# Recurrence of the next batch inside the FFN of the present one, in a kernel whose order is written by hand

## Chip, core and metric
The kernel runs on one core of one Trainium2 chip. The metric is the device time of one execution in microseconds. Matrix products run on PE (TensorE), reductions, scans and elementwise work on DVE (VectorE), exponentials and most copies out of PSUM on ACT (ScalarE), small powers and indirect DMAs on POOL (GpSimd). SP issues the other DMAs.

## What is computed
Three layers in a row over 4 batches of 1024 tokens with 256 channels, with the sum taken after each:

```
h = pool(x)                                     # tanh layer, softmax over one entry, weighted sum
h = h + rwkv(layernorm(h))                      # time mixing (wkv scan), output product, FFN with gate
h = h + sparse(layernorm(h))                    # attention of 16 heads over the 512 tokens with the highest gate
# wkv, per channel over t:
p = max(pp, u + k);  y = (e^(pp-p) aa + e^(u+k-p) v) / (e^(pp-p) bb + e^(u+k-p))
# FFN: x + sigmoid(xr @ Wr) * (relu(xk @ Wk)^2 @ Wv),  256 -> 1024 -> 256
# sparse: keep 512 of 1024 by sigmoid gate, softmax(q k / 4) v, Wo, times gate, added back in place
```

## The kernel before
Each engine has its own queue, filled in the order in which the code calls it, and semaphores join them. There are four laps, one for each batch b, and a tail. `LAPS` gives each lap (b, a, c, n) = (b, b-1, b-2, b+1): a lap runs the FFN of b, the score maxima of a, the rest of the attention of c and the first norm and projections of n. Each engine's `iteration` writes out the order within a lap.

A lap of the kernel before goes so. DVE starts with the recurrence of b (`wkv`, two halves of 128 channels, steps 0 to 17 each, its first operation a scan at L1290, its last the product into KB at L1352), with ACT supplying exponentials (`wkv_exp`, `r_exp`, `wkv_quotient`). Meanwhile PE and ACT do steps 2 to 15 of the attention of c: `key_scores` (L695), `exps` (L1030), `values` (L712). A step is 4 heads against 128 keys; its two exponentials of 128x1024 go to two of four probability buffers (`SLOTS`: two in PR, one in AT, one in SEL). After four steps `heads_out` (L1037) copies the heads. Then PE multiplies by WO (`output`, L584), DVE adds and normalises, and the FFN follows: 16 units (`hidden`, L607, relu and square on ACT at L983 and L985), 4 gate banks (`ffn_gate`, L597), 4 banks of products (`hidden_products`, L619). Into these are put `kept`, `own_values`, `query_key` and `stack` of a, then 32 `query_scores` (L675), each reduced to its maxima by DVE (L1474). `turn_x`, `tanh_layer`, `energies`, `norm` and `project` of n follow. At the end `gates` and `rank` (DVE L1452 to L1463, counts on PE L553 and L555) find the 512 tokens, POOL scatters them to DRAM, and SP loads them as SEL (L364) for the next lap.

PSUM is handed out by two rings in program order: `banks` (three of 512 columns) and `pairs` (two of 1024). A claim waits until the holder that many claims earlier has been emptied. Scores, key scores, q and k, stacks, turned x, tanh and energies all use the two pairs. GROWS, GT and RWIDE share EE with the recurrence's exponential of r.

## Time and profile before
| what | value |
|---|---|
| median of 3 runs | 1047.3 us (1045.87 to 1047.42) |
| profiled execution, its time | 1048.9 us |
| its span, first to last instruction | 1046.7 us |
| busy PE, DVE, ACT, POOL | 801.5, 632.1, 454.8, 107.9 us |
| mean granted PE clock | 0.852 |

The span and the time differ by 2.2 us that lie around the span. A share of busy time is an average over stretches that have different bounds.

### The profile page before, as it was taken

What the parts mean: (1) busy time and instruction counts of PE and PEld (TensorE: products, weight loads), DVE (VectorE), ACT (ScalarE), POOL (GpSimd) and SP (SyncE); (2) the same over time, 40 slices, a digit from 0 to 9 for tenths busy, and PEclk for the clock granted to TensorE, in tenths of its full rate; (3) what the DMA queues carried; (4) which work ended last, traced back from release to release, by engine and by line L of the source; (5) the groups of instructions that cost most, each with busy time, mean ns of one, the idle gap of its engine ahead of it and who ended that gap; (6) DMA issues with size and microseconds to landing.
All of it is one profiled execution on the core that took longest, in us unless ns stands there. A gap on an engine that the chain in (4) does not pass through costs nothing.

```text
span 1046.7 us, 9529 instructions
## 1 busy us (share of the span) xinstructions
PE 801.5 (77%) x3428; PEld 434.2 (41%) x3428; DVE 632.1 (60%) x1098; ACT 454.8 (43%) x575; POOL 107.9 (10%) x103
## 2 busy tenths in 40 slices
PE   4450699970499978966989888768889967896894
PEld 3220476630345636412646545313546453352223
DVE  1688706689755697886735778795726863108511
ACT  2143175243164432496356322694445315741381
POOL 0100001031000010320020010400020003020002
PEclk8585699985699999886999999977989996995588
DMA  8000000011000000100010000000010000010001
GB/s 286 0 0 1 0 1 21 20 51 30 0 1 1 1 23 23 49 13 1 21 21 1 23 1 24 18 3 0 21 21 1 23 23 22 21 21 2 1 4 20
DMA packets 19804, 21.23 MB, mean 20 GB/s; under 512 B 4269, under 2 KB 17319, under 8 KB 19504
## 3 DMA queue, kind: packets, MB, share of 16 engines
q1 hardware_dynamic: 15920, 16.42, 4.9%
q0 software_dynamic: 3840, 4.22, 2.4%
q8 instruction: 28, 0.46, 0.2%
q14 instruction: 16, 0.13, 0.0%
HBM read 11.96 MB, written 10.78 MB: 22 GB/s over the span
## 4 chain that ended last, share of the span: by engine, by line
PE 47%; DVE 27%; ACT 12%; issue 9%; DMA 1%; POOL 1%; SPq 0%; DVEq 0%; POOLq 0%; ACTq 0%
PE PA L607 8%; PE PA L619 8%; PE PA L573 6%; DVE NM L1474 5%; PE PA L584 3%; PE PO L712 3%; PE PA L597 3%; PE PC L743 2%; PE PC L640 2%; PE PC L675 2%; PE PC L695 2%; ACT PR L1030 2%; DVE XN L1324 2%; DVE STATS L1189 2%; PE PC L523 2%
## 5 line engine op out<-in xcount | busy, mean ns | idle before, releaser
L1474 DVE TENSOR_REDUCE NM<-PC 128x2 f32<-128x1024 f32 x128 | 151.3, 1218 | 129.3 <-PE PC L675 129.2
L607 PE MATMUL PA<-MA,WKF 128*128 128x512 f32 x256 | 132.0, 650 | 0.6 <-DVE MA L1392 0.6
L619 PE MATMUL PA<-WVF,VR 128*128 128x256 f32 x512 | 117.1, 385 | 0.0
L619 PEld LDWEIGHTS PA<-WVF,VR 128*128 128x128 f32 x512 | 96.9, 192 | 19.8 <-issue 7.5
L584 PE MATMUL PA<-WO,KB 128*128 128x256 f32 x128 | 36.7, 453 | 85.5 <-DVE KB L1352 85.5
L695 PE MATMUL PC<-QS,KS 64*128 64x512 f32 x256 | 68.9, 570 | 41.2 <-ACT PR L1030 18.9
L675 PE MATMUL PC<-KS,QS 64*128 64x512 f32 x256 | 70.1, 567 | 32.5 <-DVE NM L1474 20.9
L983 ACT ACTIVATE V<-PA 128x512 f32<-128x512 f32 x64 | 38.2, 597 | 90.4 <-PE PA L607 90.3
L422 POOL TENSOR_TENSOR RS<-VE,HALF 128x4 f32<-128x4 f32 x16 | 16.3, 1020 | 590.9 <-DVE VE L1417 348.1
L695 PEld LDWEIGHTS PC<-QS,KS 64*128 64x128 f32 x256 | 26.7, 220 | 116.3 <-ACT PR L1030 54.1
L1030 ACT ACTIVATE PR<-PC 128x1024 f32<-128x1024 f32 x64 | 62.3, 1029 | 27.9 <-PE PC L695 27.8
L607 PEld LDWEIGHTS PA<-MA,WKF 128*128 128x128 f32 x256 | 47.6, 201 | 55.4 <-issue 50.6
L584 PEld LDWEIGHTS PA<-WO,KB 128*128 128x128 f32 x128 | 28.9, 232 | 96.7 <-issue 51.3
L675 PEld LDWEIGHTS PC<-KS,QS 64*128 64x128 f32 x256 | 26.3, 213 | 93.1 <-DVE NM L1474 49.9
L418 POOL TENSOR_TENSOR HOLD<-HALF 128x1 f32<-128x1 f32 x25 | 17.3, 694 | 270.9 <-ACT EE L1046 195.6
L892 ACT ACTIVATE XN<-PA,VEC 128x512 f32<-128x512 f32 x32 | 23.7, 777 | 49.4 <-PE PA L506 49.0
L712 PE MATMUL PO<-PR,VV 128*32 128x512 f32 x256 | 43.1, 753 | 1.4 <-DVE RANK L1463 0.8
L436 POOL DMA_INDIRECT kept_d<-KBT,RANK x32 | 41.4, 1295 | 9.0 <-issue 9.0
L712 PE MATMUL PO<-AT,VV 128*32 128x512 f32 x128 | 40.5, 717 | 1.3 <-ACT SEL L1030 1.3
L985 ACT ACTIVATE VR<-V 128x512 f32<-128x512 f32 x64 | 40.3, 630 | 2.0
L712 PE MATMUL PO<-SEL,VV 128*32 128x512 f32 x128 | 40.5, 717 | 0.0
L920 ACT ACTIVATE VR<-PA 128x512 f32<-128x512 f32 x32 | 19.1, 597 | 49.0 <-PE PA L573 49.0
(179 smaller groups left out, 1386.5 us busy)
## 6 DMA issues: line engine op xcount, KB each, us to landing
HXS<-in_x SPq DMA_DIRECT2D x4, 1024.0 KB, 5.4
out_tokens<-XA SPq DMA_DIRECT2D x8, 512.0 KB, 3.0
SEL<-kept_d SPq DMA_DIRECT2D x4, 512.0 KB, 3.6
WKF<-in_w_kf SPq DMA_DIRECT2D x1, 1024.0 KB, 6.8
WVF<-in_w_vf SPq DMA_DIRECT2D x1, 1024.0 KB, 9.0
WK<-in_w_k SPq DMA_DIRECT2D x2, 256.0 KB, 6.5
WV<-in_w_v SPq DMA_DIRECT2D x2, 256.0 KB, 6.7
WO<-in_w_o SPq DMA_DIRECT2D x1, 512.0 KB, 9.8
```

The source lines that it names most:

```text
L436: pool.indirect_dma_start(out=kept_d, out_offset=bass.IndirectOffsetOnAxis(ap=RANK[:, t:t + 1], axis=0), in_=KBT[:, t, :], in_offset=None, ...
L573: m = pe.matmul(dst, w[:, c, P * d:P * d + P], src[:, c, TQ * q:TQ * q + TQ], start=c == 0, stop=c == CH - 1)
L584: m = pe.matmul(dst[:, C * j:C * j + C], KB[:, d, P * t:P * t + P], WO[:, d, :], start=d == 0, stop=d == CH - 1)
L607: m = pe.matmul(dst, WKF[:, c, P * block:P * block + P], MA[:, c, TQ * q:TQ * q + TQ], start=c == 0, stop=c == CH - 1)
L619: m = pe.matmul(dst[:, C * j:C * j + C], HID[:, f, P * t:P * t + P], WVF[:, f, :], start=f == 0, stop=f == NF - 1)
L675: m = pe.matmul(dst[:, r, :], QS[64 * r:64 * r + 64, j, P * t:P * t + P], KS[64 * r:64 * r + 64, j, :], start=True, stop=True)
L695: m = pe.matmul(dst[:, i, :], KS[64 * i:64 * i + 64, j, P * t:P * t + P], QS[64 * i:64 * i + 64, j, :], start=True, stop=True)
L712: m = pe.matmul(PO[32 * i:32 * i + 32, :], VV[:, t, 4 * g + i, :], probs[:, i % 2, :], start=t == 0, stop=t == KT - 1, tile_position=(0, 3 ...
L983: act.activation(tmp, src, ACT.Relu).then_inc(s_relu[0], 1)
L985: act.activation(HID[:, f % NF, :], tmp, ACT.Square).then_inc(s_hid[0], 1)
L1030: act.activation(SLOTS[(2 * step + n) % 4], src, ACT.Exp, scale=0.25).then_inc(s_p[0], 1)
L1474: dve.tensor_reduce(NM[:, t, 2 * j:2 * j + 2], src, AX.X, ALU.max, negate=True).then_inc(s_nm[0], 1)
```

## The change
The roles of a lap move. The recurrence and residual of n run at the end of the lap of b, and those of batch 0 ahead of lap 0. The attention of a is done wholly in the lap of b, with c left only its sums and output product. Steps stand among FFN units and products. Batches 0 to 2 have two probability buffers (`EARLY`), batch 3 has four. The FFN inner layer goes by quarters of 256 tokens: a unit covers two blocks of 256 columns in place of one of 512, and HID is half as large. Gate arguments move from EE and PP to KBT, the v projection to AT and SEL, and the rank counts to a PSUM bank of the ring. Gate rows stay in EE and wait for step 15 of the recurrence.

```
         VTN = KB[:, :, :].rearrange("p a t -> p (a t)").rearrange("p (t c) -> p t c", c=C)
-        DXN, MIXK, MIXV, MIXR = MA, MB, EB, XN[:, :, 0:T]
+        DXN, MIXK, MIXV, MIXR = VR[:, 1, :, :], MB, EB, XN[:, :, 0:T]
+        VV_IN = [AT[:, :, :].rearrange("p c t -> p (c t)"), SEL[:, :, :].rearrange("p t c -> p (t c)")]
+        R_IN = VR[:, 1, :, :]
         OUTA = EE[:, :].rearrange("p (t c) -> p t c", c=C)
         VT = VR[:, 0, :, :].rearrange("p a t -> p (a t)").rearrange("p (t c) -> p t c", c=C)
+        EQUAL = PP[:, 1:T // 2 + 1].bitcast(BF16).rearrange("p (i t) -> p i t", t=P)
         E1, E2 = MB[:, 0, :], MB[:, 1, :]
         XT = XN[:, :, 1:T + 1]
         HT = MB[:, 0, :]
...
         STAGE = PR[:, 0, 0, :].rearrange("p (m c) -> p m c", m=4)


-        SLOTS = [PR[:, 0, :, :], PR[:, 1, :, :], AT[:, :, :],
-                 SEL[:, :, :].rearrange("p t c -> p (t c)").rearrange("p (i n) -> p i n", n=CAP)]
+        EARLY = [PR[:, 0, :, :], PR[:, 1, :, :]]
+        LATE = [VR[:, i, c, :].rearrange("p (i n) -> p i n", n=CAP) for i in range(2) for c in range(CH)]
+        SLOTS = [EARLY, EARLY, EARLY, LATE]
...
-            def hidden(b, f):
-
-                q, block = divmod(f, NF)
-                dst = banks.claim(eng, b, ("hid", f))
-                for c in range(CH):
-                    eng.wait_ge(s_mk2[0], upto(b, s_mk2, CH * q + c + 1))
-                    m = pe.matmul(dst, WKF[:, c, P * block:P * block + P], MA[:, c, TQ * q:TQ * q + TQ],
-                                  start=c == 0, stop=c == CH - 1)
+            def hidden(b, u):
+
+                quarter, p = divmod(u, NF // 2)
+                dst = banks.claim(eng, b, ("hid", u))
+                at = quarter * TQ // 2
+                for i in range(2):
+                    f = 2 * p + i
+                    for c in range(CH):
+                        eng.wait_ge(s_mk2[0], upto(b, s_mk2, CH * (quarter // 2) + c + 1))
+                        m = pe.matmul(dst[:, C * i:C * i + C], WKF[:, c, P * f:P * f + P],
+                                      MA[:, c, at:at + TQ // 2], start=c == 0, stop=c == CH - 1)
                 bank_filled(m)
...
+            def iteration(b, a, c, n):
+                output(b)
+                if c is not None:
+                    sums(c)
...
+                    turn_x(n)
+                kv = banks.claim(eng, b, ("kv", 0))
+                hidden_products(b, 0, kv, 0)
+                hidden_products(b, 0, kv, 1)
+                if a is not None:
+                    stack(a, 0)
+                if n is not None:
+                    tanh_layer(n)
+                if a is not None:
+                    stack(a, 1)
+                hidden(b, 4)
+                if n is not None:
+                    energies(n)
+                some_scores(a, 0, 2)
+                hidden(b, 5)
+                if a is not None:
+                    stack(a, 2)
+                some_scores(a, 2, 4)
+                hidden(b, 6)
+                some_scores(a, 4, 6)
+                if a is not None:
+                    stack(a, 3)
+                hidden(b, 7)
+                some_scores(a, 6, 8)
+                kv = banks.claim(eng, b, ("kv", 1))
+                hidden_products(b, 1, kv, 0)
...
+                hidden_products(b, 2, kv, 0)
+                attend(a, 0)
+                hidden_products(b, 2, kv, 1)
+                if a is not None:
+                    maxima_rows(a, 1)
+                attend(a, 1)
+                for u in range(12, 16):
+                    hidden(b, u)
+                    attend(a, u - 10)
+                kv = banks.claim(eng, b, ("kv", 3))
+                hidden_products(b, 3, kv, 0)
+                attend(a, 6)
+                hidden_products(b, 3, kv, 1)
+                attend(a, *range(7, 14))
+                gate_rows(b)
+                counts = rank_clear(b)
+                for i in range(NT // 2):
+                    rank_counts(b, counts, 2 * i)
+                    rank_counts(b, counts, 2 * i + 1)
+                    if i < 2:
+                        attend(a, 14 + i)
+                if a is not None:
+                    values(a, NG * KT - 1)
+
+            def tail(c, a):
                 sums(c)
                 inverse_sums(c)
                 head_output(c)
-
-            def some_scores(a, first, end):
-                if a is not None:
-                    for i in range(first, end):
-                        query_scores(a, i)
...
             def exps(a, step):
+                back = len(SLOTS[a]) // 2
                 for n in range(2):
                     src = pairs.ready(eng, a, ("exp", 2 * step + n))

-                    if step > 1:
-                        eng.wait_ge(s_pv[0], upto(a, s_pv, step - 1))
-                    act.activation(SLOTS[(2 * step + n) % 4], src, ACT.Exp, scale=0.25).then_inc(s_p[0], 1)
+                    if step >= back:
+                        eng.wait_ge(s_pv[0], upto(a, s_pv, 2 * (step - back) + n + 1))
+                    act.activation(SLOTS[a][(2 * step + n) % len(SLOTS[a])], src, ACT.Exp, scale=0.25)\
+                       .then_inc(s_p[0], 1)
                 g, t = divmod(step, KT)
                 if t == 0 and g > 0:
                     heads_out(a, g - 1)

             def heads_out(a, g):
-                eng.wait_ge(s_pv[0], upto(a, s_pv, KT * (g + 1)))
+                eng.wait_ge(s_pv[0], upto(a, s_pv, 2 * KT * (g + 1)))
                 act.activation(OT[:, g, :], PO[:, :], ACT.Copy).then_inc(s_oT[0], 1)
...
+                quotient(n, 0, 0)
+                some_exps(a, 5)
+                recur(n, 1, 0, 1)
+                quotient(n, 0, 1)
+                some_exps(a, 6)
+                recur(n, 1, 2, 3)
+                if n is not None:
+                    r_exp(n, 1)
+                some_exps(a, 7, 8, 9)
                 gate_exp(b)
-                if n is not None:
-                    project(n, "v", range(1, 3))
+                some_exps(a, 10, 11, 12)
+                quotient(n, 1, 0)
+                some_exps(a, 13)
                 gate_rows(b)
...
+                quotient(n, 1, 1)
+                some_exps(a, 14, 15)
+                if a is not None:
                     heads_out(a, NG - 1)
-                    attention_out(a)
...
                 norm2_add(b, 0)
                 norm2_add(b, 1)
                 norm2_stats(b, 0)
...
                     inverse_sums(c)
                 norm2_shift(b, 1)
                 mix2(b, 0)
...
                 if c is not None:
                     normalise(c)
+                mix2(b, 1)
                 mix2_r(b)
                 if b == 0:
                     eng.wait_ge(s_w[0], ALL_LOADED)
                     dve.tensor_copy(KBT[:, :, C + 1:C + 2].bitcast(U32), MARK[:, 1:1 + NT].unsqueeze(2))\
                        .then_inc(s_id[0], 1)
-                all_maxima(a, 0, 12)
+                if a is not None:
+                    qk_low(a, 0)
                 ffn_gate(b, 0)
-                all_maxima(a, 12, 13)
+                if a is not None:
+                    qk_low(a, 1)
                 ffn_gate(b, 1)
-                all_maxima(a, 13, 16)
                 ffn(b, 0)
-                all_maxima(a, 16, 18)
-                ffn(b, 1)
                 if n is not None:
                     pooling(n)
-                router(b, 0)
...
-                all_maxima(a, 25, 32)
+                all_maxima(a, 9, 12)
+                ffn(b, 1)
+                router(b, 0)
...
+                all_maxima(a, 18, 20)
+                router_scales(b, 0)
+                router_logits(b, 0)
+                all_maxima(a, 20, 24)
+                recur(n, 0, 0, 1, 2, 3)
+                all_maxima(a, 24, 28)
+                recur(n, 0, 4, 5)
+                all_maxima(a, 28, 30)
+                recur(n, 0, 7)
+                all_maxima(a, 30, 32)
+                recur(n, 0, 8, 9)
+                if a is not None:
+                    max_low(a, 1)
                 ffn(b, 2)
-                if n is not None:
-                    mix(n)
+                recur(n, 0, *range(10, 16))
+                recur(n, 1, *range(4))
+                recur(n, 0, 16)
+                recur(n, 0, 17)
+                recur(n, 1, 4, 5)
+                recur(n, 1, 7, 8, 9)
                 ffn(b, 3)
                 router(b, 1)
-                if a is not None:
-                    max_low(a, 1)
+                recur(n, 1, 10)
                 router_scales(b, 1)
...
                 router_logits(b, 1)
-                if n is not None:
-                    mix_r(n)
+                recur(n, 1, 11, 12)
                 gates(b)
-                rank(b)
-                if a is not None and n is None:
-                    inverse_sums(a)
-                    normalise(a)
-
-            def tail(a):
+                recur(n, 1, 13, 14, 15)
+                recur(n, 1, 16)
+                rank(b, range(2))
+                recur(n, 1, 17)
```

In DVE's queue, where the low parts of q and k (QHL, KHL, `qk_low`) and the gate arguments (`ffn_gate`) stand, before:

```order
L1468 TENSOR_TENSOR QHL<-PC,QHL 128x1024 [waits qk_high,pair_filled]
L1468 TENSOR_TENSOR KHL<-PC,KHL 128x1024 [waits qk_high,pair_filled]
L1497 TENSOR_TENSOR OT<-OT,PC 128x1024 [waits pair_filled] x2
L1392 SCALAR_TENSOR_TENSOR MB<-EB,VEC,XN 128x512 x4
L1474 TENSOR_REDUCE NM<-PC 128x2 [waits pair_filled] x12
L1397 SCALAR_TENSOR_TENSOR EE<-EB,EE 128x1024 [waits r2_exp]
```

and now:

```order
L1443 SCALAR_TENSOR_TENSOR MB<-EB,VEC,XN 128x512 x4
L1521 TENSOR_TENSOR QHL<-PC,QHL 128x1024 [waits qk_high,pair_filled]
L1448 SCALAR_TENSOR_TENSOR KBT<-EB,KBT 128x4x256 [waits r2_exp]
L1521 TENSOR_TENSOR KHL<-PC,KHL 128x1024 [waits qk_high,pair_filled]
L1448 SCALAR_TENSOR_TENSOR KBT<-EB,KBT 128x4x256 [waits r2_exp]
L1457 TENSOR_TENSOR KBT<-KBT,PA 128x2x256 [waits r2_exp,bank_filled]
```

The subtraction into KHL stood right behind that into QHL and now has a gate argument, which waits for ACT, ahead of it.

In PE's queue in the same part of a lap, before (L597 gate banks, L675 scores, L514 the turn of x, L619 products of the FFN):

```order
L597 MATMUL PA<-WRF,MB 128x256 [waits mixed_r2,r2_out]
L597 MATMUL PA<-WRF,MB 128x256 [waits mixed_r2] x3
L675 MATMUL PC<-KS,QS 128x512 [waits k_stacked,q_stacked,maxima]
L675 MATMUL PC<-KS,QS 128x512
L514 MATMUL PC<-IDN,HXS 128x128 [waits maxima,x_in_odd]
L514 MATMUL PC<-IDN,HXS 128x128 x7
L514 MATMUL PC<-IDN,HXS 128x128 [waits maxima]
L514 MATMUL PC<-IDN,HXS 128x128 x7
L619 MATMUL PA<-WVF,VR 128x256 [waits hidden_out,r2_out]
L619 MATMUL PA<-WVF,VR 128x256 [waits hidden_out] x7
```

and now (L603 gate banks, L643 q and k, L520 the turn of x, L624 products):

```order
L603 MATMUL PA<-WRF,MB 128x256 [waits mixed_r2,r2_out]
L603 MATMUL PA<-WRF,MB 128x256 [waits mixed_r2] x3
L643 MATMUL PC<-AT,WK 128x512 [waits aT_out]
L643 MATMUL PC<-AT,WK 128x512 x3
L520 MATMUL PC<-IDN,HXS 128x128 [waits qk_low,x_in_even,stacking_ready]
L520 MATMUL PC<-IDN,HXS 128x128 x7
L520 MATMUL PC<-IDN,HXS 128x128 [waits qk_low]
L520 MATMUL PC<-IDN,HXS 128x128 x7
L624 MATMUL PA<-WVF,VR 128x256 [waits hidden_out,r2_out]
L624 MATMUL PA<-WVF,VR 128x256 [waits hidden_out] x15
```

The turn of x waited for maxima; it now waits for `qk_low`.

In ACT's queue in the attention steps with the recurrence between them (L1030, now L1055, are exponentials of scores, the L937 to L946 and now L958 to L967 those of the recurrence), before:

```order
L1030 ACTIVATE SEL<-PC 128x1024 [waits values_done,pair_filled]
L1030 ACTIVATE PR<-PC 128x1024 [waits values_done,pair_filled] x2
L1030 ACTIVATE AT<-PC 128x1024 [waits values_done,pair_filled]
L1030 ACTIVATE SEL<-PC 128x1024 [waits values_done,pair_filled]
L943 ACTIVATE EB<-EB 128x1024 [waits num_den]
L1030 ACTIVATE PR<-PC 128x1024 [waits values_done,pair_filled] x2
L1037 ACTIVATE OT<-PO 128x512 [waits values_done]
L937 ACTIVATE MB<-MB 128x1024 [waits exp_args] x2
```

and now, from r's exponential to the last of the recurrence:

```order
L1055 ACTIVATE PR<-PC 128x1024 [waits values_done,pair_filled] x2
L958 ACTIVATE EB<-EB 128x1024 [waits exp_args] x2
L950 ACTIVATE EE<-VR 128x1024 [waits num_den,r_out]
L952 ACTIVATE EE<-EE 128x1024 [waits r_exp]
L1055 ACTIVATE PR<-PC 128x1024 [waits values_done,pair_filled] x4
L1063 ACTIVATE OT<-PO 128x512 [waits values_done]
L1055 ACTIVATE PR<-PC 128x1024 [waits values_done,pair_filled] x2
L1010 ACTIVATE ZE<-ZC 128x8 [waits gate_logits]
L1055 ACTIVATE PR<-PC 128x1024 [waits values_done,pair_filled] x6
L1063 ACTIVATE OT<-PO 128x512 [waits values_done]
L964 ACTIVATE EB<-EB 128x1024 [waits num_den]
L1055 ACTIVATE PR<-PC 128x1024 [waits values_done,pair_filled] x2
```

The exponentials went to PR, AT and SEL in turn and now go to the two halves of PR alone; ZE (the gate's exponential) stands between steps, where it stood among the projections.

## Rows read from the trace of the kernel before
**Rows 1.** Page, part 1: engine, busy us, share, instructions.
```profile
PE 801.5 (77%) x3428; PEld 434.2 (41%) x3428; DVE 632.1 (60%) x1098; ACT 454.8 (43%) x575; POOL 107.9 (10%) x103
...
PE   4450699970499978966989888768889967896894
```
**Rows 2.** Stretches: from:to us, length, busy per engine, PE clock, DMA, GB/s.
```profile
108.20:276.70 168.50, 115.58 (x458) 73.53 (x458) 112.98 (x233) 66.56 (x89) 21.61 (x15) 0.80 0.06 19
276.70:494.20 217.50, 184.97 (x783) 94.82 (x783) 153.70 (x268) 110.23 (x138) 20.34 (x15) 0.90 0.04 13
494.20:723.80 229.60, 194.11 (x862) 104.36 (x858) 157.79 (x274) 113.08 (x143) 26.75 (x23) 0.92 0.06 13
723.80:922.60 198.80, 172.77 (x827) 100.56 (x826) 95.82 (x182) 82.75 (x108) 21.34 (x25) 0.91 0.07 17
494.20:541.70 47.50, 42.08 (x202) 28.85 (x198) 23.55 (x54) 17.95 (x26) 7.73 (x10) 0.99 0.09 17
541.70:666.00 124.30, 111.75 (x481) 64.89 (x484) 87.53 (x178) 49.55 (x69) 6.48 (x5) 0.97 0.05 12
666.00:723.80 57.80, 40.27 (x185) 10.63 (x185) 46.72 (x43) 45.58 (x50) 12.54 (x10) 0.77 0.03 9
```
**Rows 3.** Waits of PE: us in total, times, longest.
```profile
PE PA L584 <- DVE KB L1352: 85.5, 4, 25.7
```
**Rows 4.** Waits of DVE.
```profile
DVE NM L1474 <- PE PC L675: 129.2, 49, 14.0
```
**Rows 5.** Timeline of PE in lap 2: start, length, instruction, count.
```profile
502.84 1.97 PE L723 MATMUL PC<-IDN,OT 128*128 128x128 f32 x16
...
512.67 3.60 PE L640 MATMUL PC<-AT,WQ 128*128 128x512 f32 x8
...
547.79 1.99 PE L607 MATMUL PA<-MA,WKF 128*128 128x512 f32 x4
549.70 0.50 PE L675 MATMUL PC<-KS,QS 64*128 64x512 f32 x2
...
569.14 3.62 PE L619 MATMUL PA<-WVF,VR 128*128 128x256 f32 x16
```
**Rows 6.** Timeline of PE and DVE, lap 0, output to first FFN unit.
```profile
108.17 9.13 PE L584 MATMUL PA<-WO,KB 128*128 128x256 f32 x30 [19.58 <-DVE KB L1352]
...
111.20 0.69 DVE L1359 TENSOR_TENSOR XA<-XA,PA 128x512 f32<-128x512 f32 x1 [3.09 <-PE PA L584]
...
126.16 4.34 PE L607 MATMUL PA<-MA,WKF 128*128 128x512 f32 x5 [0.62 <-DVE MA L1392]
```
**Rows 7.** Timeline of ACT, one pass over the gate arguments.
```profile
568.13 1.06 ACT L969 ACTIVATE EE<-EE 128x1024 f32<-128x1024 f32 x1
```
**Rows 8.** Timeline of attention steps; the last row with a low clock.
```profile
890.08 1.07 PE L712 MATMUL PO<-PR,VV 128*32 128x512 f32 x8
891.61 1.94 ACT L1030 ACTIVATE PR<-PC 128x1024 f32<-128x1024 f32 x2
893.43 0.61 ACT L1037 ACTIVATE OT<-PO 128x512 f32<-128x512 f32 x1
...
901.55 0.61 ACT L1037 ACTIVATE OT<-PO 128x512 f32<-128x512 f32 x1
...
721.88 1.93 PE L712 MATMUL PO<-PR,VV 128*32 128x512 f32 x8
```
**Rows 9.** Timeline of DVE, first and last instruction of a rank.
```profile
657.03 0.29 DVE L1452 TENSOR_SCALAR ABOVE<-EE,GC 128x128 bf16<-128x128 f32 x1 [2.28 <-ACT EE L993]
...
665.73 0.17 DVE L1463 CAST RANK<-PO 128x8 uint32<-128x8 f32 x1 [0.30 <-PE PO L555]
```
**Rows 10.** Ranks of batch 0, SP's load of its tokens, landing time (page, part 6).
```profile
224.13 0.17 DVE L1463 CAST RANK<-PO 128x8 uint32<-128x8 f32 x1 [0.30 <-PE PO L555]
...
242.44 0.37 SPq L364 DMA_DIRECT2D SEL<-kept_d  x1
...
SEL<-kept_d SPq DMA_DIRECT2D x4, 512.0 KB, 3.6
```

474 lines of the change are left out of this document (233 added, 241 removed).

## Prediction
> **What bounds the kernel now.** I read the busy shares first. PE is busy 77% of the span and DVE 60% [rows 1]; neither is full, so the next view is the stretches of each lap [rows 2]. A lap is counted here from the first matmul of `output(b)` to the next one: 168.5 us for lap 0, 217.5 for lap 1, 229.6 for lap 2, 198.8 for lap 3 up to the transposes of `kept(3)`, then 124.1 for the tail. The last three rows of that group cut lap 2 into its regimes. For 47.5 us (norm, mixes, q and k) PE works 42.1 and DVE 23.6. For 124.3 us (FFN with the scores) PE works 111.8, so it is nearly full. For 57.8 us (the recurrence) DVE works 46.7 and PE 40.3. The waits name the hole in that last regime: PE stands 85.5 us in four waits before `output` for DVE's last product into KB [rows 3]. In the FFN regime it is DVE that waits, 129.2 us for scores [rows 4]. So the bound changes side within each lap, and the question is whether the new order lets the two sides overlap.
>
> **The change part by part.** The work stays the same. FFN units become 8 instructions of 256 columns where they were 4 of 512; in the trace 16 such instructions take 3.62 us and 4 of 512 take 1.99 [rows 5], so a unit stays near 1.9 us and I cost this edit at nothing. I work out a lap from its last rank count to the next lap's last rank count. The stretches are A (to the first score reduction), B (the 32 reductions) and C (attention, recurrence, rank).
>
> *Lap 2, stretch A.* PE now has ahead of the first scores: output 7.2, sums 2.0, four banks of transposes 2.0, inverse 2.1, head output 7.2, six FFN units 12, kept 1.1, own values 3.7, four gate banks 8, q and k 7.2, turn of x 2.2, first products 7.2, two stacks 2.8, tanh 3.7, energies 1.8, two scores 1: 71 us, by the unit times of [rows 5] (transposes and stacks scaled from the 1.97 for 16). DVE is idle for much of it, as it is now before the first reduction. To that come three holes on PE:
> - The seam. `residual` (2.7 us) now stands behind the rank and ahead of the adds. In lap 0 the way from the first add to the first FFN unit is 111.20 to 126.16 us with 9 us of cold `output` inside it [rows 6]; with `inverse_sums` and `normalise` in the DVE queue, and head output now ahead of the first unit, I get 21 us until head output may start, against 15 us of PE work: 6 us.
> - The turn of x. Its second bank pair is freed by `qk_low(1)`, and DVE's queue has `ffn_gate(0)` ahead of that. This needs three passes of ScalarE at 1.06 us [rows 7] that start only behind its copy of k. That is 3.2 + 1.2 + 1.2 us, of which I take 5.5 as idle PE.
> - Stack and tanh take turns in two bank pairs, and DVE's pooling waits for an exponential that ScalarE has behind the sixth FFN unit: 3.5 us.
>
> A is 71 + 15 = 86 us. In the kernel before, the first reduction of lap 2 comes 47.5 us after `output` starts.
>
> *Lap 2, stretch B.* DVE works 157.8 us in lap 2. A holds 32 of it (the 23.6 of its first stretch, residual 2.7, gates, first FFN product). C holds 54: the recurrence is 46.7 - 2.7 = 44 us, of which 8.7 (first scan, arguments, first V product) are now in B, so 35.4 remain; with rank 8.9 (657.03 to 665.90) [rows 9], and ffn, router and logits about 10. B is the rest, 72 us. The scores for it are only 32 x 0.5 us of PE, with 68 us of PE work in all, so B is bound by DVE and I add 5 us where it waits for scores behind FFN products: 77 us.
>
> *Lap 2, stretch C.* Attention now has two probability buffers. With four, heads come out every 8.12 us for four steps (893.43 to 901.55), 2.03 us per step, which is ScalarE's two exponentials and nothing else [rows 8]. With two, the first exponential of a step needs half of the values of the step before, and PE has those queued behind the second key score, which needs the bank pair that the last exponential frees. From the end of that exponential: a half score and its way 0.5, half of the 1.07 us values and the way 0.6, then two exponentials 1.94: 3.1 us per step. Steps 0 to 6 lie among FFN work and are bound by PE: products 14.4, four units 8, 7 scores 0.9, 6 values 1.07, rows 0.6 = 36 us. Behind them ScalarE has step 7 and four recurrence functions (5), five steps at 3.1 (15.5), and a wait for the gate logits, since DVE takes them late behind the recurrence (2.5). Gate rows share buffer EE with the recurrence, so the rank stands at the very end: quotient 1, step 13 1.9, copy 1, rank 8.9 and one product 1.2 = 14. C is 36 + 23 + 14 = 73.
>
> Lap 2 is 86 + 77 + 73 = 236 us against 229.6: +6.4. Lap 1 lacks sums, inverse and head output (11.3): 225 against 217.5, +7.5, and `kept(0)` now stands early: ranks to SP's load took 18.3 us (224.13 to 242.44) [rows 10] and 3.6 to land, against 20.7 of cover: +1.3.
>
> *Lap 0* has no attention. DVE runs the 44 us recurrence of batch 1 beside the second half of the FFN where it now stands alone. By the same count the rank ends 162 us after `output(0)`, and the first add of batch 1 comes 8 us earlier than now: -8.
>
> *Lap 3* has no recurrence to hide, and yet all of attention is drawn out to 3.1 us per step. A is 70 (without turn, tanh, energies and their holes); B is 45 of DVE and 9 of turn-taking at the two bank pairs, 54; C is 36 + 7 x 3.1 + 3.9 + 9 = 71, where the rank stands behind step 13 by PE's order. That is 195. Only then go the scatter and the load, 22 us [rows 10], against 15 of cover: `kept(3)` at 217 against 198.8, +18. The tail is alike, 124.1.
>
> Sum: -8 + 7.5 + 1.3 + 6.4 + 18 = +25. The profiled execution has span 1046.7 and time 1048.9 (1.6 above the median 1047.3): 1048.9 + 25 = **1074 us**. What carries doubt: the two-buffer step lies between 2.03 (nothing lost) and about 4 (the values at half clock take 1.93 us [rows 8] where the warm row has 1.07). Over 17 uncovered steps that is -19 to +15. The holes of A and B could vanish but for the seam (-30). The likeliest case's own range is 1052 to 1092.
>
> A rule of the Trainium skill speaks against this forecast. Perfetto Trace Analysis, Optimization Strategy, says that where a kernel has regimes with different busiest engines, interleaving the regimes can help. It is the first rival below, and the regimes of [rows 2] are of that kind.
>
> **The rivals.**
> - *The overlap works (faster).* Each lap goes down to PE's work plus the seam: 185.0 + 6, 194.1 + 8 and 172.8 + 8 [rows 2] for 217.5, 229.6 and 198.8, so -26.5, -27.5 and -18, and -8 in lap 0: 80 us, 969. For it: DVE's 158 us fit under PE's 194, and the 85.5 us wait goes. Against it: both queues are in order and A has 30 us of DVE idle that B then lacks. It decides if the first reduction of lap 2 comes less than 70 us after the seam. A weaker form, where B and C lose 12 us less per lap than I count, ends near 1020 to 1040.
> - *No change.* Steps at 2.6 us and a lap 3 rank that costs 5 less: 1048 +- 2.
> - *Half clock.* If PE idles enough in C that its granted clock falls as in the last row of [rows 2] (0.77), steps take 4 us: 1074 + 15 and more in the rank, 1089 to 1105.
>
> **How the numbers follow.** The forecast 60%; full overlap 13%; partial overlap 17%; no change 5%; half clock above 1095 5%. A difference under 0.2% (2 us) can't be told from none. Faster is 13 + 17 = 0.30, same 0.05, slower 0.65. The range 1000 to 1095 leaves out the full overlap and the worst half-clock case, 18 in 100.
>
> **What would show it.** The wait of `output` for KB should be gone from PE's list (85.5 to under 25, where only batch 0 has it). New rows should be: the turn of x waiting for KHL of `qk_low`, about 5 us in two laps; key scores and ScalarE's exponentials waiting on each other with heads 12 us apart late in the lap; DVE's idle before the reductions falling from 129 us to under 80; PE's clock below 0.95 late in the laps; SEL waited for in the tail. The forecast is wrong if heads come out every 8 to 9 us there, or if B runs in 65 us.

## The result, and the profile after

The changed kernel takes 1113.2 us (median of 4 runs, 1112.4 to 1113.8) beside 1047.4 us for the kernel before on the same chip: ratio 1.063, 95% interval 1.0612 to 1.0648. It is slower, as forecast, but by 66 us where 25 were forecast, and outside the range. In this part "lap" runs from the first add of `norm2_add(b)` to the next one, the last lap ends at the transposes of `kept(3)`. All in us, from the timelines of the two profiled executions; the forecast column is the sum of the prediction, put on the times of before.

| | before | forecast | after |
|---|---|---|---|
| start to first add | 111.2 | 111.2 | 109.9 |
| lap 0 | 168.5 | 160.5 | 158.8 |
| lap 1 | 217.2 | 226.0 | 241.1 |
| lap 2 | 230.8 | 237.2 | 254.8 |
| lap 3 to `kept(3)` | 195.0 | 213 | 224.9 |
| tail | 124.1 | 124.1 | 122.0 |

So lap 0 and the tail came as forecast, and the error lies in laps 1, 2 and 3, with 15, 18 and 12 us. The first view after is the busy row of PE and its clock (page, parts 1 and 2), which stand against [rows 1]:

```profile
PE 833.1 (75%) x3684; PEld 508.0 (46%) x3684; DVE 629.0 (57%) x1098; ACT 456.0 (41%) x575; POOL 96.6 (9%) x103
...
PEclk9775899966888889867988889858897879896598
```

DVE and ACT do what they did. PE is busy 32 us more for the same work; its mean granted clock is 0.822 for 0.852, so it ran more of that work at the low clock. The waits of PE (total, times, longest), against [rows 3]:

```profile
PE PA L590 <- DVE KB L1403: 40.3, 2, 20.7
PE PC L678 <- DVE NM L1527: 31.7, 41, 3.4
PE PC L698 <- ACT PR L1055: 30.1, 30, 2.9
PE PC L544 <- DVE GC L1489: 24.8, 1, 24.8
PE PC L667 <- DVE NM L1527: 18.9, 10, 4.0
PE PA L559 <- DVE PP L1510: 15.9, 12, 5.1
...
PE PA L512 <- DVE VR L1245: 12.0, 5, 4.3
PE PC L520 <- DVE KHL L1521: 11.5, 2, 5.8
...
PE PC L746 <- DVE OT L1553: 9.9, 4, 4.1
```

The 85.5 us of `output` for KB have become 40.3. Where these waits stood is seen in the timeline; `output` waits once for each half of the recurrence. Before, for batch 0 (its second wait, at 108.17, is in [rows 6]), batch 1 and batch 3:

```profile
87.39 1.19 PE L584 MATMUL PA<-WO,KB 128*128 128x256 f32 x2 [20.70 <-DVE KB L1352]
255.88 1.19 PE L584 MATMUL PA<-WO,KB 128*128 128x256 f32 x2 [25.69 <-DVE KB L1352]
276.65 8.52 PE L584 MATMUL PA<-WO,KB 128*128 128x256 f32 x30 [19.58 <-DVE KB L1352]
723.74 8.98 PE L584 MATMUL PA<-WO,KB 128*128 128x256 f32 x32
```

After, batch 0, and the hole at the end of lap 0, where the rank waits for the gates (GC):

```profile
86.13 1.19 PE L590 MATMUL PA<-WO,KB 128*128 128x256 f32 x2 [20.70 <-DVE KB L1403]
249.37 1.94 PE L544 MATMUL PC<-IDN,GC 128*128 128x128 f32 x8 [24.81 <-DVE GC L1489]
```

All four waits of before belong to batches 0 and 1, whose recurrences had no attention beside them; `output` of batches 2 and 3 waited for nothing, as the attention of two batches before filled that time. The change took away the 45.3 us of batch 1, and in lap 0 PE now waits 24.8 us for GC, where it had no such wait. The 20.70 and 19.58 us of batch 0 stay. In the later laps there was no such wait to win, and short waits are new: key scores for exponentials (L698), scores and stacks for reductions (L678, L667), the turn of x for KHL (L520), head output for the normalised heads (L746). The stretches of laps 2 and 3 (from:to, length, busy PE, PEld, DVE, ACT, POOL, PE clock, DMA share, GB/s), each lap cut at its first and last score reduction as the prediction does with A, B and C:

```profile
504.80:597.30 92.50, 75.64 (x332) 57.25 (x332) 31.58 (x74) 36.42 (x49) 17.71 (x20) 0.91 0.10 18
597.30:680.80 83.50, 68.84 (x234) 39.02 (x235) 70.98 (x118) 29.35 (x40) 3.94 (x2) 0.86 0.03 8
680.80:758.40 77.60, 63.06 (x356) 29.58 (x354) 54.06 (x84) 47.42 (x56) 1.92 (x1) 0.75 0.03 8
758.40:838.40 80.00, 68.77 (x284) 51.63 (x284) 30.57 (x68) 30.25 (x42) 17.69 (x20) 0.86 0.11 20
838.40:900.90 62.50, 46.71 (x174) 28.09 (x173) 44.19 (x59) 13.67 (x20) 1.04 (x1) 0.77 0.03 10
900.90:973.10 72.20, 57.83 (x363) 29.84 (x361) 18.49 (x58) 37.81 (x46) 1.01 (x1) 0.91 0.03 9
```

Lap 2 has A 92.5 (forecast 86), B 83.5 (77), C 77.6 (73); lap 3 has 80 (70), 62.5 (54) and 72.2 (71). In the timeline lap 1 has A 80.1 (76, with the 1.3 of the load), B 83.1 (77) and C 76.5 (73). The clock of whole laps fell from 0.90 to 0.92 before to 0.83 to 0.85. Where it fell is seen in C. This is PE's timeline (start, length, instruction, count, and in brackets the wait ahead of it) in lap 2 and then in lap 3:

```profile
716.63 1.62 PE L698 MATMUL PC<-QS,KS 64*128 64x512 f32 x4 [2.92 <-ACT PR L1055]
718.17 1.93 PE L713 MATMUL PO<-PR,VV 128*32 128x512 f32 x8
...
726.02 1.71 PE L698 MATMUL PC<-QS,KS 64*128 64x512 f32 x4 [1.17 <-ACT PR L1055]
727.65 1.93 PE L713 MATMUL PO<-PR,VV 128*32 128x512 f32 x8
730.76 1.71 PE L698 MATMUL PC<-QS,KS 64*128 64x512 f32 x4 [1.17 <-ACT PR L1055]
...
744.98 1.97 PE L544 MATMUL PC<-IDN,GC 128*128 128x128 f32 x8 [1.17 <-ACT PR L1055]
```

```profile
948.66 0.49 PE L698 MATMUL PC<-QS,KS 64*128 64x512 f32 x2 [1.17 <-ACT PR L1055]
949.58 0.50 PE L698 MATMUL PC<-QS,KS 64*128 64x512 f32 x2 [0.42 <-ACT PR L1055]
950.01 1.07 PE L713 MATMUL PO<-PR,VV 128*32 128x512 f32 x8
952.25 0.51 PE L698 MATMUL PC<-QS,KS 64*128 64x512 f32 x2 [1.17 <-ACT PR L1055]
```

The same step with the same two buffers takes 730.76 - 726.02 = 4.74 us where the values take 1.93, and 952.25 - 948.66 = 3.59 where they take 1.07. The windows of PE alone (length, busy, clock) say which clock was granted:

```profile
703.00:716.50 13.50, 10.71 (x60) 0.99 0.00 0
716.50:745.00 28.50, 20.72 (x73) 0.50 0.06 19
...
937.00:959.50 22.50, 12.12 (x73) 1.00 0.07 23
```

0.50 is the lower level (1.2 GHz), 1.00 the upper (2.4 GHz). In lap 1 four of the six steps ran at the lower level (464.13 to 478.26, and 485.51), and two between them (478.26 to 485.51) at the upper. At 1.2 GHz each half of key scores and of values is twice as long, and both halves lie on the loop from exponential to exponential.

The other new place is the seam. PE at the start of lap 3:

```profile
782.22 9.90 PE L746 MATMUL PC<-WO,OT 128*128 128x256 f32 x32 [4.07 <-DVE OT L1553]
791.96 3.62 PE L616 MATMUL PA<-MA,WKF 128*128 128x256 f32 x16
797.65 1.64 PE L634 MATMUL PC<-IDN,SEL 128*128 128x128 f32 x8 [2.08 <-ACT EE L1072]
```

Head output waits 4.07 us for its operand, then takes 9.90 where 7.2 stood in the sum, and `kept(2)` waits for ScalarE behind it.

### The profile page after: what moved, and what is told of

Read it like the earlier page. It is cut to its first block, busy times and chain, and to the rows that moved or that the text cites. A ratio compares the mean times of both kernels' runs of the same rounds, so it can differ in the third digit from the quotient of the medians.

```text
span 1111.5 us, 10011 instructions
## 1 busy us (share of the span) xinstructions
PE 833.1 (75%) x3684; PEld 508.0 (46%) x3684; DVE 629.0 (57%) x1098; ACT 456.0 (41%) x575; POOL 96.6 (9%) x103
## 4 chain that ended last, share of the span: by engine, by line
PE 36%; issue 30%; DVE 21%; ACT 6%; POOL 4%; DMA 1%; SPq 0%; DVEq 0%; POOLq 0%; ACTq 0%
PE PA L616 8%; DVE NM L1527 6%; PE PA L624 6%; PE PA L579 3%; PE PC L643 2%; PE PA L603 2%; PE PC L746 2%; POOL kept_d L442 2%; PE PO L713 2%; DVE STATS L1237 2%; PE PC L678 2%; PE PC L529 1%; PE PC L698 1%; PE PC L667 1%; PE PA L653 1%
## 5 line engine op out<-in xcount | busy, mean ns | idle before, releaser
L1527 DVE TENSOR_REDUCE NM<-PC 128x2 f32<-128x1024 f32 x128 | 148.9, 1213 | 67.9 <-PE PC L678 67.7
L616 PE MATMUL PA<-MA,WKF 128*128 128x256 f32 x512 | 144.0, 438 | 1.2 <-DVE MA L1443 1.2
L1055 ACT ACTIVATE PR<-PC 128x1024 f32<-128x1024 f32 x96 | 93.0, 1021 | 98.9 <-PE PO L713 70.1
L616 PEld LDWEIGHTS PA<-MA,WKF 128*128 128x128 f32 x512 | 109.0, 221 | 37.8 <-issue 18.4
L624 PE MATMUL PA<-WVF,VR 128*128 128x256 f32 x512 | 121.7, 395 | 0.0
L624 PEld LDWEIGHTS PA<-WVF,VR 128*128 128x128 f32 x512 | 99.8, 198 | 24.0 <-issue 7.6
L678 PE MATMUL PC<-KS,QS 64*128 64x512 f32 x256 | 71.9, 598 | 38.5 <-DVE NM L1527 31.7
L698 PE MATMUL PC<-QS,KS 64*128 64x512 f32 x256 | 66.3, 558 | 35.2 <-ACT PR L1055 30.1
L1004 ACT ACTIVATE VR<-PA 128x512 f32<-128x512 f32 x64 | 38.3, 598 | 130.1 <-PE PA L616 130.1
L698 PEld LDWEIGHTS PC<-QS,KS 64*128 64x128 f32 x256 | 26.5, 217 | 94.1 <-ACT PR L1055 53.8
L713 PE MATMUL PO<-PR,VV 128*32 128x512 f32 x384 | 68.8, 768 | 0.4 <-ACT PR L1055 0.2
L678 PEld LDWEIGHTS PC<-KS,QS 64*128 64x128 f32 x256 | 27.5, 230 | 86.0 <-DVE NM L1527 56.5
L590 PE MATMUL PA<-WO,KB 128*128 128x256 f32 x128 | 35.3, 442 | 40.3 <-DVE KB L1403 40.3
L590 PEld LDWEIGHTS PA<-WO,KB 128*128 128x128 f32 x128 | 28.4, 227 | 49.8 <-issue 24.8
L1448 DVE SCALAR_TENSOR_TENSOR KBT<-EB,KBT 128x1024 f32<-128x1024 f32 x8 | 9.8, 1226 | 57.2 <-ACT KBT L992 57.2
L1006 ACT ACTIVATE VR<-VR 128x512 f32<-128x512 f32 x64 | 40.3, 630 | 2.0
L746 PE MATMUL PC<-WO,OT 128*128 128x256 f32 x128 | 32.9, 422 | 9.9 <-DVE OT L1553 9.9
L1055 ACT ACTIVATE VR<-PC 128x1024 f32<-128x1024 f32 x32 | 30.9, 1034 | 20.5 <-PE PC L698 20.3
L424 POOL TENSOR_TENSOR HOLD<-HALF 128x1 f32<-128x1 f32 x25 | 11.9, 478 | 270.5 <-ACT EE L1072 149.8
```

Source lines behind the costliest of these rows:

```text
L590: m = pe.matmul(dst[:, C * j:C * j + C], KB[:, d, P * t:P * t + P], WO[:, d, :], start=d == 0, stop=d == CH - 1)
L616: m = pe.matmul(dst[:, C * i:C * i + C], WKF[:, c, P * f:P * f + P], MA[:, c, at:at + TQ // 2], start=c == 0, stop=c == CH - 1)
L624: m = pe.matmul(dst[:, C * j:C * j + C], HID[:, f, P * j:P * j + P], WVF[:, f, :], start=f == 0, stop=f == NF - 1)
L678: m = pe.matmul(dst[:, r, :], QS[64 * r:64 * r + 64, j, P * t:P * t + P], KS[64 * r:64 * r + 64, j, :], start=True, stop=True)
L698: m = pe.matmul(dst[:, i, :], KS[64 * i:64 * i + 64, j, P * t:P * t + P], QS[64 * i:64 * i + 64, j, :], start=True, stop=True)
L713: m = pe.matmul(PO[32 * i:32 * i + 32, :], VV[:, t, 4 * g + i, :], SLOTS[a][n % len(SLOTS[a])][:, i % 2, :], start=t == 0, stop=t == KT - ...
```

## The experiments

The theory after the result: three things of the new order cost the time, the step with two probability buffers, the order in the seam, and the order of `qk_low`; the rest is turn-taking. The rivals: the smaller matmuls of the FFN, the low clock as a cause by itself, and the recurrence, which could set the length of a lap whatever PE does. "Before" was run beside each group, with medians of 1046.9 to 1048.1 us; ratios are to it. Differences in us are to the 1113.2 of the changed kernel, which was itself run beside 1047.4, so some 1 us of each is not sure.

### Four buffers late in the lap

```diff
-        SLOTS = [EARLY, EARLY, EARLY, LATE]
+        def slot(a, step, n):
+            if a == B - 1:
+                return LATE[(2 * step + n) % 4]
+            return LATE[n] if step >= 7 and step % 2 else EARLY[n]
```

> The kernel after the change, with one edit: from step 7 of an attention on, the probabilities go in turn to four buffers (the two of PR and the two halves of VR that held the FFN's inner layer, which nothing reads by then), so an exponential waits for the values of two steps before instead of one. Theory (the step with two buffers is the dear part): in laps 1 and 2 the steps 8 to 13 took 4.74 us each at the low clock, in lap 3 3.58 us; with four they should take about 2.0 to 2.2 us, as in the kernel before. That takes 6 x 2.6 = 16 us from laps 1 and 2 each and 6 x 1.5 = 9 from lap 3: about 1113 - 35 to 40 = 1073 to 1078 us. Rival 1 (the recurrence on DVE or the gates set the end of the lap, and attention only fills the time): the heads come faster, the rank stays where it is, under 10 us gained, 1103 to 1113. Rival 2 (PE's low clock alone makes the steps long): the clock stays low, a step is bound by PE at 3.6 us, about 1095.

Measured 1087.6 us, ratio 1.038 (1.0356 to 1.0408): -25.5. From rank to rank laps 1, 2 and 3 lose 6.6, 7.9 and 10.8 us. The whole is 10 us above the theory's range and fits neither rival. The theory holds in lap 3; in laps 1 and 2 it got half of its 16, and the timeline says why. ScalarE in lap 2, then PE:

```profile
713.48 1.94 ACT L1058 ACTIVATE VR<-PC 128x1024 f32<-128x1024 f32 x2
720.92 0.21 ACT L1013 ACTIVATE ZE<-ZC 128x8 f32<-128x8 f32 x1 [5.50 <-DVE ZC L1484]
```

```profile
709.23 1.62 PE L701 MATMUL PC<-QS,KS 64*128 64x512 f32 x4 [2.91 <-ACT VR L1058]
710.78 1.93 PE L716 MATMUL PO<-VR,VV 128*32 128x512 f32 x8
712.64 1.22 PE L701 MATMUL PC<-QS,KS 64*128 64x512 f32 x4
```

The faster steps ran into the exponential of the gate logits, which ScalarE has in its queue ahead of step 10 and for which it now waits 5.5 us (1.43 in the changed kernel), and the first of them ran at the low clock and were bound by PE. A stall that was hidden behind a slower one came out. The laps got shorter with the recurrence as it was, so it did not set their length; with the faster steps it does, in part, by way of the logits, which DVE takes among its products.

### Two buffers in the kernel before

```diff
-                    probs = SLOTS[(2 * step + i // 2) % 4]
+                    probs = SLOTS[i // 2] if step > 1 and a < B - 1 else SLOTS[(2 * step + i // 2) % 4]
...
-                    if step > 1:
-                        eng.wait_ge(s_pv[0], upto(a, s_pv, step - 1))
+                    if step > 2 and two:
+                        eng.wait_ge(s_pv[0], upto(a, s_pv, 2 * (step - 1) + n + 1))
```

> The kernel before the change, with one edit: from step 2 of batches 0, 1 and 2 on, attention uses two probability buffers instead of four, each exponential waiting for the half of the values of the step before (as in the changed kernel). Theory (two buffers cost 1.5 us a step at the high clock and 2.7 at the low one): attention(2), which stands alone, 14 steps, +22 to +38; attentions 0 and 1, which stand beside the recurrences of batches 2 and 3, go from under 58 us to 14 x 3.6 to 4.7 = 50 to 66 us, so 0 to +10 each. Sum 1047 + 22 to 58: likely 1085 us. Rival (the step was long only for what lay around it in the changed kernel): under 1060.

Measured 1111.9 us, ratio 1.061 (1.059 to 1.0639): +64 in a kernel with the old order, above the theory's 22 to 58. That it is as large as the loss of the change is chance: here three times 14 steps pay. Heads of attention 2 come 18.96 us apart (920.11, 939.08, 958.04) where they were 8.12 apart [rows 8]: 4.74 us per step, at the low clock. Laps 1, 2 and 3 get 16, 18 and 34 us longer, where 0 to 10 stood for each of the first two: beside the recurrence the steps also take 4.74 us (key scores of lap 2 at 696.74, 701.48 and 706.22). In the changed kernel only 6 or 7 steps of each lap stand without FFN work beside them, and two more buffers gave 25.5 us back.

### FFN units of 256 columns in the kernel before

```diff
-                    m = pe.matmul(dst, WKF[:, c, P * block:P * block + P], MA[:, c, TQ * q:TQ * q + TQ],
-                                  start=c == 0, stop=c == CH - 1)
+                for half in range(2):
+                    at = TQ * q + C * half
...
+                        m = pe.matmul(dst[:, C * half:C * half + C], WKF[:, c, P * block:P * block + P],
+                                      MA[:, c, at:at + C], start=c == 0, stop=c == CH - 1)
```

> The kernel before the change, with one edit: each FFN unit is written as eight matmuls of 256 columns instead of four of 512, into the same bank and with the same waits. Theory: no cost, 1045 to 1050 us. Rival (the smaller instructions cost weight loads of their own that do not hide): 64 units x 0.1 to 0.3 us = 1054 to 1066.

Measured 1046.6 us, ratio 0.999 (0.9969 to 1.0009). The edit that I cost at nothing costs nothing that these runs can tell; that rival is out.

### The second qk_low first

```diff
-                ffn_gate(b, 0)
                 if a is not None:
                     qk_low(a, 1)
+                ffn_gate(b, 0)
                 ffn_gate(b, 1)
```

> The kernel after the change, with one edit: in DVE's order the second qk_low stands ahead of the first ffn_gate. Theory: the turn of x waited 5.8 and 5.7 us for KHL in laps 1 and 2; the wait goes, and as nothing else holds the first products and the scores, each of the two laps gets shorter by 4 to 5.5 us: 1102 to 1105 us. Rival: the time is given back at the next hand-over (the first products' unit wait for ScalarE's gate passes, or the scores for DVE's reductions): 1110 to 1113.

Measured 1104.7 us, ratio 1.054 (1.0502 to 1.0569): -8.4, as the theory had it. The wait of the turn of x for KHL is gone, and laps 1 and 2 are each 4.4 us shorter from rank to rank, lap 3 is not (it turns no x).

### Head output behind two FFN units

```diff
                 norm2(b, 1)
-                if c is not None:
-                    head_output(c)
                 hidden(b, 0)
                 hidden(b, 1)
+                if c is not None:
+                    head_output(c)
                 if a is not None:
                     kept(a)
```

> The kernel after the change, with one edit: on TensorE the head output of the batch two before stands behind the first two FFN units instead of ahead of them. Theory: in lap 2 it waited 2.5 us for the normalised heads and then ran 8.73 us at the low clock, where 7.2 is the time at the high one; the FFN units need only the first mix and can go first. Laps 2 and 3 gain 2 to 4 us each: 1105 to 1109 us. Rival: the kept rows and their values then come later, ScalarE's copy for own values and q and k move by the same, nothing gained: 1111 to 1115.

Measured 1096.6 us, ratio 1.048 (1.0443 to 1.0518): -16.6, more than twice the theory. Lap 2 gains 6.8 us, lap 3 10.2. PE at the start of lap 3:

```profile
772.52 3.86 PE L616 MATMUL PA<-MA,WKF 128*128 128x256 f32 x16 [1.14 <-ACT XN L909]
776.22 7.07 PE L746 MATMUL PC<-WO,OT 128*128 128x256 f32 x32
783.13 1.04 PE L634 MATMUL PC<-IDN,SEL 128*128 128x128 f32 x8
```

The wait of 4.07 us for the heads and the 2.08 us behind them are filled with the units, and head output takes 7.1 us instead of 9.9, for the clock is back up by then: 1.14 of wait stands where 4.07 and 2.08 stood (-5.0), and -2.8 by the clock, 8 of the 10.2; where the rest comes from was not followed.

### TensorE kept busy by matmuls of zeros

```diff
+            def fill(step):
+                if len(self_rank) and 8 <= step < 14:
+                    for _ in range(40 if step == 8 else 12):
+                        pe.matmul(self_rank[0][:, 0:P], NONE[:, :], NONE[:, :], start=True, stop=True)
```

> The kernel after the change, with one edit: ahead of the key scores of steps 8 to 13 TensorE runs matmuls of zeros into the bank of the rank counts (40 of 128x128 in bfloat16 before step 8, 12 before each of the others), so that it is not idle where it waits for ScalarE. They add nothing to what is computed. Theory (the steps take 4.74 us in laps 1 and 2 for the granted clock falls to 0.50 after TensorE's 2.9 us wait ahead of step 8, where lap 3 with the same two buffers and no such wait kept 1.00 and 3.58 us): the clock stays high, six steps gain 1.16 us each in two laps and the rank some more: 1095 to 1101 us. Rival (the clock falls anyway): the filling costs its own time, 1113 to 1122.

Measured 1104.1 us, ratio 1.056 (1.052 to 1.0594): -9.0, though PE runs more, and 3 us above the theory's range. The clock in the window of the naked steps (those with no FFN work beside them) of lap 2, against 0.50 above:

```profile
714.00:742.00 28.00, 21.84 (x180) 0.88 0.06 19
```

So the low clock follows PE's idleness, and filling it wins 9 us. The gain is not where the theory put it. From rank to rank laps 1 and 2 lose only 2.1 and 1.7 us, where 7 and more were expected, since the faster steps run into the gate logits here too:

```profile
729.55 0.21 ACT L1019 ACTIVATE ZE<-ZC 128x8 f32<-128x8 f32 x1 [3.68 <-DVE ZC L1490]
```

Lap 3, whose six steps had the upper clock already, loses 5.8; its head output takes 7.14 us for 9.90, so part of that is the clock in the seam. The 9 us are therefore what this filling wins, not the price of the low clock in the steps. Which idleness brings the clock down, the next run tells.

### ScalarE's order alone

The edit also puts DVE's gates behind the last recurrence products.

```diff
                 recur(n, 1, 2, 3)
+                some_exps(a, 7, 8)
                 if n is not None:
                     r_exp(n, 1)
-                some_exps(a, 7, 8, 9)
+                some_exps(a, 9, 10, 11)
                 gate_exp(b)
-                some_exps(a, 10, 11, 12)
-                quotient(n, 1, 0)
-                some_exps(a, 13)
+                some_exps(a, 12, 13)
+                quotient(n, 1, 0)
```

> The kernel after the change (two probability buffers), with ScalarE's order alone changed: the two passes over r of the second half behind step 8, the exponential of the gate logits behind step 11, the quotient of the second half behind step 13, and DVE's gates behind the last recurrence products. Theory (the clock falls because of TensorE's 2.9 us wait ahead of step 8, which these passes make): it stays high in laps 1 and 2, six steps gain 1.16 us each as in lap 3, 1113 - 14 = 1097 to 1101 us, as with the filling (1104). Rival (two buffers leave TensorE idle enough that the clock falls some steps later anyway): 1107 to 1114.

Measured 1116.3 us, ratio 1.067 (1.0636 to 1.0702): no gain, the theory fell, and the time is 2 us above the rival's range too. PE in lap 2:

```profile
718.74 0.49 PE L698 MATMUL PC<-QS,KS 64*128 64x512 f32 x2 [1.26 <-ACT PR L1055]
719.57 0.57 PE L698 MATMUL PC<-QS,KS 64*128 64x512 f32 x2 [0.33 <-ACT PR L1055]
720.06 1.93 PE L713 MATMUL PO<-PR,VV 128*32 128x512 f32 x8
723.17 1.71 PE L698 MATMUL PC<-QS,KS 64*128 64x512 f32 x4 [1.17 <-ACT PR L1055]
```

The wait of 2.92 us is down to 1.26, and yet the values right behind it run at half speed (one step at 727.91 has the upper clock again, those from 731.56 to 745 the lower). No wait as long as 2.9 us is needed: PE was busy without a gap from 710.4 to 717.5, then came waits of 1.26 and 0.33 us, and the clock was down at 720.06. The Trainium skill (TensorE: Matmul & The Clock Gate, A second HAM failure mode: psum-queue depth-cycling) tells of another kernel in which frequent short idles between groups of matmuls made the clock swing between its two levels; these rows agree. It is not certain to fall: lap 3 of the changed kernel kept 1.00 for 22 us with the same pattern, while in this run the clock falls in lap 3 too (values of 1.93 us at 946.50).

### The stacks ahead of the scores

```diff
-                some_scores(a, 0, 2)
                 hidden(b, 5)
                 if a is not None:
                     stack(a, 2)
-                some_scores(a, 2, 4)
                 hidden(b, 6)
-                some_scores(a, 4, 6)
                 if a is not None:
                     stack(a, 3)
+                some_scores(a, 0, 2)
                 hidden(b, 7)
```

> The kernel after the change, with one edit on TensorE: stacks 2 and 3 of the queries and keys stand ahead of the first scores, and the first twelve scores are spread over the units and products behind them (0 1, 2 to 4, 5 to 7, 8 to 11). Theory: TensorE waits 18.9 us in ten waits for the reductions that free the bank pairs of the stacks; without them each of laps 1, 2 and 3 gets 3 to 5 us shorter: 1098 to 1104 us. Rival (DVE bounds the stretch of the reductions, so a wait of TensorE there costs nothing and a later first score costs what it delays): 1110 to 1118.

Measured 1115.0 us, ratio 1.067 (1.0615 to 1.0722): no gain over the whole, as the rival said, but not for its reason alone. PE's waits for reductions:

```profile
PE PC L678 <- DVE NM L1525: 47.9, 51, 3.7
```

The 18.9 us of the stacks have gone over to the scores (31.7 + 18.9 = 50.6 before the edit, 47.9 now). What the edit does to the stretches of lap 2 is seen in the window from its first score reduction to the last recurrence scan ahead of C:

```profile
595.98:672.70 76.72, 63.51 (x212) 35.95 (x213) 70.82 (x116) 24.18 (x35) 3.94 (x2) 0.87 0.03 8
```

B is 76.7 us where it was 83.5, and A, which now holds the stacks, 95.9 where it was 92.5: laps 1 and 2 gain 3.4 us each. Lap 3 loses 8.7: A and B together 3.0 (87.5 and 57.9 for 80 and 62.5), C 5.7. In C the clock falls within the two-buffer steps, which it had not done before, and so its last stretch is granted 0.77 (900 to 974) instead of 0.91:

```profile
936.61 0.71 PE L698 MATMUL PC<-QS,KS 64*128 64x512 f32 x2 [1.17 <-ACT PR L1053]
937.53 0.80 PE L698 MATMUL PC<-QS,KS 64*128 64x512 f32 x2 [0.20 <-ACT PR L1053]
938.25 1.94 PE L713 MATMUL PO<-PR,VV 128*32 128x512 f32 x8
```

### The edits together

Four of them (four buffers, `qk_low`, head output, and gate logits behind step 11):

> The kernel after the change, with four edits together: four probability buffers from step 7 on (1087.6 alone), the second qk_low ahead of the first ffn_gate (1104.7 alone, -8.4), head output behind the first two FFN units, and the exponential of the gate logits behind step 11 with the gates on DVE behind the last recurrence products (with four buffers ScalarE stood 5.5 us for the logits in front of step 10). Theory (separate holes, which add up): 1087.6 - 8.4 - 5 - 2 x 4 = 1066 us, and still slower than before, since what is left is the time that scores and reductions lose to each other. Rival (the holes hide one another): 1075 to 1085.

Measured 1055.7 us, ratio 1.009 (1.0064 to 1.0122). The three edits that were run alone sum to -50.5, all four give -57.5: they add up, and some 7 us come on top. From rank to rank these lie in laps 1 and 2, 3.5 us in each beyond the sum of the single edits there, and none in lap 3; in these two laps stood the 5.5 us wait for the gate logits. Moving them was not run alone.

With the rank of the last lap four steps earlier:

> As the four edits together, and one more: in the last lap, which has no recurrence, gate rows and rank counts stand behind step 11 of attention instead of step 13, and the last four steps lie between the counts. Theory: DVE and TensorE count while ScalarE takes its exponentials, 3 to 6 us less than the four edits alone (about 1061). Rival (the gate logits are not there earlier, so the last steps wait behind the rank): same or 2 to 4 us more.

Measured 1058.1 us, ratio 1.011 (1.0075 to 1.0149): no gain, the rival. The last lap is 2.0 us shorter from rank to rank (192.4 for 194.4), and the tail is longer by more.

With the stacks early and ScalarE's order of above (six edits):

> The four edits together (1055.7), with the stacks ahead of the scores, and on ScalarE the two passes over r of the second half behind step 8 and the quotient of the second half behind step 13, where ScalarE waited 3.3 us for DVE. Theory: 1055.7 - 10 to 14 for the stacks - 2 x 2 for ScalarE's order and the clock that stays up ahead of step 8: 1038 to 1044 us, at or under the kernel before. Rival (as for the stacks alone, and ScalarE's order gains nothing since the gates set the end): 1053 to 1058.

Measured 1045.7 us, ratio 0.999 (0.9968 to 1.0016): 67.5 us below the changed kernel and no longer to be told from the kernel before; 1044 was the end of the theory's range. ScalarE's order gained nothing with two buffers; here it and the stacks give 10 us together. From rank to rank laps 1 and 2 lose 6.8 and 5.3 us against the four edits, of which the stacks, tried alone, make 3.4; the rest may be ScalarE's, which was not run apart with four buffers.

With a last lap of its own:

> The six edits together (1045.7), with the last lap written for itself, as it has no projections between its scores: the stacks as in the changed kernel there (the earlier stacks cost that lap 8.7 us when tried alone), and the FFN's third products and units 12 and 13 between the scores 20 to 31, where the granted clock was 0.70 to 0.79. Theory: the third lap's stretch of reductions stays as long as DVE makes it, but TensorE works beside it, 10 us of its work leave the stretch behind, and the clock stays up: 1032 to 1040 us, below the kernel before. Rival (the third products delay the reductions as much as they shorten what follows): 1042 to 1048.

```diff
+                    hidden_products(b, 2, kv, 0)
+                    some_scores(a, 20, 23)
+                    hidden_products(b, 2, kv, 1)
+                    some_scores(a, 23, 26)
+                    hidden(b, 12)
```

Measured 1043.9 us, ratio 0.996 (0.9937 to 0.9984), the lowest median of all. The 0.4% are small beside the spread of single runs (1039.2 to 1048.0; the kernel before beside it 1040.8 to 1049.3). Against the six edits it is the same (lap 3 from rank to rank 197.3 and 195.5 us), so its theory fell: the stretch of reductions was not what the last lap is short of. The laps of the six edits, against the table above: 159.5, 217.9, 225.8, 209.7, tail 122.5. The new order gains 9 us in lap 0 and 5 in lap 2 over the kernel before, and gives 15 back in lap 3.

## Why the prediction was wrong

The direction was right, with its reasons in the main; the size was not, and the range missed. The excess over the forecast is 40 us. By stretches A has some 21 of it, B 21 and C 9 (laps 1 to 3 together); the load of SEL, lap 0, start and tail came out 11 us shorter than forecast. In C the part ahead of step 8 was about 5 us shorter than forecast in laps 1 and 2 (35.8 for 41) and hid part of what the steps behind it cost, which was some 16 us more than their terms over the three laps. So three terms failed, of like size: the two-buffer step, the time of PE and its idleness in A, and the waiting in B. By its steps:

- **The wait of `output` for KB, read as the hole in the recurrence stretch.** Misread: [rows 3] gives a total and no place. All four waits belong to batches 0 and 1, none to the 57.8 us stretch of lap 2 that they were to explain. There most of PE's 17.5 idle us stood in four waits for ScalarE's exponentials (5.22 us at 681.53, then 3.13, 3.27 and 3.19). The sum did not use the 85.5, so the forecast does not fall by it, but the rival of full overlap leaned on it. 40.3 us are left where "under 25, only batch 0" stood: it is only batch 0, with one wait for each half. Lap 0 came as forecast (-9.7 for -8).
- **FFN in quarters costs nothing.** Right, shown alone for the split of the matmuls (0.999).
- **The step with two buffers, 3.1 us.** Failed. It measured 3.59 us at the upper clock: the repeated waits, 1.17 and 0.42 us, show that I took the ways between the engines too short. And it measured 4.74 us in lap 2 and in four of six steps of lap 1, above the end of "about 4" that I gave it. I had the half-speed values in [rows 8], but I doubled them alone, as one part of the loop; the key scores double too. In lap 2 steps 8 to 13 took 28.4 us, where the sum has 15.5 for five, 1.9 for the last and 2.5 for the gate logits, 19.9. I made the low clock a rival of 5%, with the condition "if PE idles enough", and priced it at 15 us, 1105 at most; its condition came in laps 1 and 2, but the time lies above its range as well, as A and B were short too.
- **The seam, 6 us of idle, with head output ahead of the units, and A as a whole.** Failed too. A came to 92.5 and 80 us for 86 and 70. In lap 2 PE's idle time is 16.9 us for the 15 that stood there, and its work 75.6 for 71: the last values of the attention (2.84 us at 504.87), which A's list lacks, and head output (8.73 for 7.2), inverse and first products (8.64 for 7.2), which ran in part at the low clock. In lap 3 the idle time is 11.2 us for 6, and the work 68.8 for 64, head output alone 9.9 for 7.2. I asked when the operand is ready, and found it (23.7 us after the rank for 21), but charged head output 7.2 us at the upper clock directly behind a string of waits, and did not see `kept` wait on ScalarE behind it. Moving it is worth 16.6 us.
- **The turn of x, 5.5 us in each of two laps.** Right: 5.75 in the trace, 4.4 per lap by experiment.
- **B, 72 of DVE and 5 of waiting.** DVE's 72 is right (71.0), the waiting mis-sized: 12.5 us for 5. With the stacks ahead of the scores B is 76.7, the 77 of the sum, so the excess of laps 1 and 2 is the stacks that take turns with the reductions at two bank pairs; I had priced that turn-taking in A, at 3.5 us, and half of what leaves B comes back there. In lap 3's B (62.5 for 54) DVE waits 16.4 us for scores that stand behind FFN units and products, where 9 stood; why they are so late stays open, for neither the stacks nor FFN work between its scores made that lap shorter.
- **DVE's idle time before the reductions, under 80.** Right: 67.7 us for 129.
- **SEL waited for in the tail.** Wrong: from the rank to the transposes of `kept(3)` it took 16.4 us, not 22, and PE waited 0.4.
- **The rival of full overlap (969).** The change does hide the recurrence, but the kernel before had it half hidden: attention of the batch two before and its own rank ran beside it. With the recurrence moved away, these stand alone at the end of the lap. The Trainium skill's advice (Perfetto Trace Analysis, Optimization Strategy) to interleave regimes is worth, here, what the mended kernel shows, between nothing and 0.4%. The same section says that an idle gap that repeats can mean too few buffers. Part of this loss is of that kind: the 1.17 us gap at every step, and 25.5 us back with two more buffers.
